# Two attention weights sets and the first relational convolution rearranged in a four-layer graph network

### What is the reference?

```
def gat_layer(x, W, a_s, a_d, b, edge_index, concat):
    h = (x @ W).reshape(n, H, C)
    e = leaky_relu(alpha_s[src] + alpha_d[dst], 0.2)     # alpha_s, alpha_d: h times a_s, a_d
    e = exp(e - segment_max(e, dst)[dst])
    alpha = e / (segment_sum(e, dst)[dst] + EPS)
    return segment_sum(h[src] * alpha, dst) + b

def rgat_conv(x, W, q, k, b, src, dst, etype, heads, out_ch, n_nodes):
    xr = einsum('nd,rdf->rnf', x, W)
    oi = xr[etype, dst]
    oj = xr[etype, src]
    alpha = leaky_relu(oi @ q + oj @ k, 0.2)
    e = exp(alpha - segment_max(alpha, dst)[dst])
    a = e / (segment_sum(e, dst)[dst] + EPS)
    return segment_sum(a * oj, dst) + b                  # per head
```

### What was edited?

- The set-up turns and weighs relation 0 alone; the head loop does relation 1; relation 2's pieces of W are loaded during the last heads and turned and weighed between the steps of the second attention layer's softmax. The greatest count is turned earlier, and two masks later.
- The identity matrix is built once and shared by both blocks; the main block's small first transfers are issued from SyncE's queue.
- In the first relational convolution u and v of all 12 rounds lie in one [128, 192] tile that is turned by 4 transposes of 48 columns at product tile 16; each round then spreads its rows from that. Exponentials of the first tiles are formed from product tile 19 on, and the low halves of the first 4 probability tiles are made by VectorE.
- The two result tiles of a head come after tiles 6 and 9 of the next head, where both came after tile 5; its denominators are read at tile 5. Products of the first head wait for their relation's rows alone. One weight split (pass 39) comes after the last probability tile.
- In the first head, ScalarE splits two weight tiles at other steps.

```diff
-EARLY_R = 2
+EARLY_R = 1
+EARLY_TILES = 4
+HEAD_R = 1
+LAST_R = 2
...
                 if done == 5:
                     acc, w_raw, _ = split_early(early)
                     sp.wait_ge(hot_used, spans[last][1])
-                    for i in range(2, 8):
+                    for i in range(2, EARLY_R * WT_PIECES):
                         load_piece(sp, i)
                     sp.dma_start(acc, x).then_inc(res_in, 16)
-                    for i in range(8, EARLY_R * WT_PIECES):
-                        load_piece(sp, i)
                     for p in range(3):
                         sp.dma_start(w_raw[:, p], weights[0, p]).then_inc(raw_in[p], 16)
                 sp.wait_ge(out16_ready, done + 1)
...
+                if g == 2:
                     pe.wait_ge(most_ready, 1)
-                    pe.wait_ge(mask_dve, NB + 1)
-                    nc.tensor.transpose(ps[0:1, 1, 0, 0:P], most[:], ident_f[:]).then_inc(turned, 1)
+                    pe.wait_ge(mask_act, 1)
+                    nc.tensor.transpose(ps[0:1, 1, 0, 0:P], most[:], ident_f[:]).then_inc(most_turned, 1)
+            pe.wait_ge(flag_ready, 1)
+            turn_mask(1)
+            turn_mask(2)
             for r in range(EARLY_R):
                 pe.wait_ge(wk_copied, r + 1)
                 for k in range(KB):
                     column = 8 * (EARLY_R * k + r)
                     mm = nc.tensor.transpose(ps[:, 0, 0, column:column + 8], wk_rows[:, r, k * P:(k + 1) * P], ident_f[0:8, 0:8])
             mm.then_inc(wk_turned, 1)
+            turn_mask(3)
...
-    return W_AT + 12 * h + s + 2 * max(h - 1, 0) + (2 if h and s > 5 else 0)
+    return W_AT + 12 * h + s + 2 * max(h - 1, 0) + (1 if h and s > 6 else 0) + (1 if h and s > 9 else 0)
...
-            if h and s == 5:
-                items += [(h - 1, None, 0), (h - 1, None, 1)]
+            if h and s in (6, 9):
+                items.append((h - 1, None, s // 9))
...
+            with sp.Fori(6, 30) as j:
+                load_pass(j)
+            sp.wait_ge(prod_done, 4 * 26)
+            for i in range(WT_PIECES):
+                _, t, n = piece_at(i)
+                sp.dma_start(last_raw[:, i], weights[32 + 2 * LAST_R + n, t]).then_inc(last_in, 16)
+            with sp.Fori(30, PASSES) as j:
                 load_pass(j)
...
+                if i < EARLY_TILES:
+                    continue
...
+            pe.wait_ge(last_in, 16 * WT_PIECES)
+            turn_last(0)
+            turn_last(1)
+            pe.wait_ge(acc_added, 70)
+            weigh_last(0)
+            turn_last(2)
             pe.wait_ge(kc_ready, 9)
             turn_source()
+            weigh_last(1)
+            turn_last(3)
             pe.wait_ge(q_ready, 17)
             spread_source()
+            for g in range(2, 5):
+                weigh_last(g)
+                turn_last(g + 2)
             pe.wait_ge(uv_ready, 9)
-            turn_small(uvc[:, 0, 0], 4)
+            turn_small(uvc_of[0], 4)
+            weigh_last(5)
+            turn_last(7)
             pe.wait_ge(q_ready, 18)
             spread_uv()
+            weigh_last(6)
+            turn_last(8)
+            weigh_last(7)
+            weigh_last(8)
+
+            def turn_last_weights():
+
+                pe.wait_ge(wk_hi, 2)
+                for k in range(KB):
...
+            def turn_all_uv():
+                pe.wait_ge(uv_ready, 10)
+                for m in range(NB):
+                    mm = nc.tensor.transpose(ps[0:48, 6, m * P:(m + 1) * P], uvc[:, 48 * m:48 * (m + 1)], ident[:])
+                mm.then_inc(misc_done, 24)
+
+            def spread_one(g, w):
+                v = 2 * g + w
+                return nc.tensor.matmul(ps[:, 6 + g % 2, :], sel[0:48, v:v + 1].to_broadcast([48, P]), alpha[0:48, :],
+                                        start=True, stop=True)
+
+            def spread_v(g):
                 if g >= 2:
                     pe.wait_ge(x_pre, tile_at((g - 2) // REL3, (g - 2) % REL3 * NB + NB - 1) + 1)
-                for m in range(NB):
-                    mm = nc.tensor.transpose(ps[0:4, 6 + g % 2, m * P:(m + 1) * P], uvc[:, g % REL3, g // REL3, m, :], ident[:])
-                mm.then_inc(misc_done, 1)
-
-            def spread_v(g):
-                pe.wait_ge(q_ready, 19 + g)
-                nc.tensor.matmul(ps[:, 6 + g % 2, :], pick[:, 1:2].to_broadcast([4, P]), q_rows, start=True, stop=True).then_inc(misc_done, 1)
+                spread_one(g, 1).then_inc(v_done, 1)
             def spread_u(g):
                 pe.wait_ge(vb_ready, 10 + g)
-                nc.tensor.matmul(ps[:, 6 + g % 2, :], pick[:, 0:1].to_broadcast([4, P]), q_rows, start=True, stop=True).then_inc(u_done, 1)
+                spread_one(g, 0).then_inc(u_done, 1)
             for r in range(REL3):
                 for u in range(8):
@@ -1088,19 +1143,18 @@
                         spread_relation(1)
...
-                    elif t == 20:
-                        pe.wait_ge(uv_ready, 10)
-                        turn_uv(0)
-                    elif t == 21:
+                    elif t == 16:
+                        turn_all_uv()
+                    elif t == 17:
+                        pe.wait_ge(q_ready, 30)
                         spread_v(0)
-                    elif t == 22:
+                    elif t == 18:
                         spread_u(0)
-                        turn_uv(1)
-                    elif t == 23:
                         spread_v(1)
-
...
+                if h == 0:
+                    pe.wait_ge(rows_low, 8 * (r + 1))
+                elif h == 1 and r == 0:
+                    pe.wait_ge(tile_copied, 88)
                 for s in range(NB):
-                    if s == 0 and g + 1 < rounds:
-                        spread_u(g + 1)
-                    elif s == 1 and g + 2 < rounds:
-                        turn_uv(g + 2)
-                    elif s == 3 and g + 2 < rounds:
+                    if s == 0 and g + 2 < rounds:
                         spread_v(g + 2)
+                    elif s == 2 and g + 2 < rounds:
+                        spread_u(g + 2)
                     pe.wait_ge(x_lo, tile_at(h, r * NB + s) + 1)
                     begin, end = r == 0 and s == 0, r == REL3 - 1 and s == NB - 1
                     for a in range(2):
...
+                            if not with_last:
+                                split_high(j_rows + 1, 1)
...
-                    if not with_last:
-                        copy_weights(0, 2)
-                    split_high(j_rows + 3, 1)
-                    if not with_last:
-                        copy_weights(2, 4)
+                    if with_last:
+                        split_high(j_rows + 3, 1)
+                    else:
+                        copy_weights(0, 4)
...
+            copy_weights(0, 2, WT_GROUPS)
             copy_rows(41, 2)
+            copy_weights(2, 7, WT_GROUPS)
             copy_rows(43, 4)
+            copy_weights(7, 8, WT_GROUPS)
             copy_v(44)
...
+                        if s % 4 == 3 and tile // 4 + 2 < REL3 * HEADS1:
+                            copy_v1(tile // 4 + 2)
+                        if (h, s) == (HEADS1 - 1, REL3 * NB - 1):
+                            split_high(39, 1)
...
+                    if t == 16:
+                        act.wait_ge(misc_done, 69)
+                        copy(alpha[0:48, :], ps[0:48, 6, :]).then_inc(q_ready, 12)
+                    elif t == 17 or t == 18:
+                        copy_v1(t - 17)
+                    elif t >= 19:
+                        exp_item(t - 19)
+                        high_item(t - 19)
+            for i in range(5, len(items) + 1):
...
+            def head_denominators(h):
+                dve.wait_ge(p_used, 12 * (h + 1))
+                denominators(ps[:, 4 + h % 2, :])
...
+                    if h and s == 5:
+                        head_denominators(h - 1)
                 else:
-                    if c == 0:
-                        dve.wait_ge(p_used, 12 * (h + 1))
-                        denominators(ps[:, 4 + h % 2, :])
-                        dve.wait_ge(rd_done, 8 + h + 1)
+                    if c == 0 and h == HEADS1 - 1:
+                        head_denominators(h)
...
+                if 2 <= i < EARLY_TILES + 2:
+                    low(W_AT + i - 2, y_ring1[(i - 2) % 3], prob[:, 1, i - 2, :], prob[:, 0, i - 2, :])
```

More of the change, by code:

```diff
@@ L549, in sem @@
             return ctx.enter_context(nc.semaphore(name))
+        with nc.sbuf_tensor("last_raw", [P, WT_PIECES, 2, HW], F32) as last_raw:
+            pass
         cols_x = sb("cols_x", [P, 2, KB, N], F32R)
@@ L579, in graph_layers @@
         uv1 = sb("uv1", [P, 2, REL3, HEADS1, NB], F32)
-        uvc = sb("uvc", [P, REL3, HEADS1, NB, 4], F32)
+        uvc = sb("uvc", [P, REL3 * HEADS1 * NB * 4], F32)
+        uv_parts = uvc[:].rearrange("p (m a h r w) -> p r w a h m", m=NB, a=2, h=HEADS1, r=REL3)
```

(39 more changed lines are left out.)

172 lines of the change are left out of this document (82 added, 90 removed).

### What does the profiler show before the change?

One profiled execution on the slowest core, in us unless ns is written; L12 is line 12 of the kernel. 1 busy time (PEld: TensorE's weight loads), 2 busy tenths in 40 slices (PEclk: granted clock), 3 DMA queues, 4 the chain that ended last, 5 costly groups with the idle time before them and its releaser, 6 DMA issues. The chain is left out here.

```text
span 1947.8 us, 26928 instructions
## 1 busy us (share of the span) xinstructions
PE 1809.3 (93%) x8997; PEld 1512.9 (78%) x8997; DVE 1236.8 (63%) x2166; ACT 720.1 (37%) x1159; POOL 697.6 (36%) x386
## 2 busy tenths in 40 slices
PE   8999898999999999879988798979999999999797
PEld 3444585999999998768966588977777888899776
DVE  9998476878887886667547856664324232453635
ACT  0203634445444444422466634313224223332221
POOL 1666231323323422212776655402233332423311
PEclk9999999999999999979989899979999999999989
DMA  1002632222212321112410022122222222323320
GB/s 20 18 4 75 243 113 81 73 66 90 89 50 88 101 67 59 49 46 102 136 49 1 1 76 71 49 95 61 71 77 81 79 88 72 92 85 101 96 91 33
DMA packets 54199, 143.08 MB, mean 73 GB/s; under 512 B 13780, under 2 KB 13908, under 8 KB 53076
## 3 DMA queue, kind: packets, MB, share of 16 engines
q1 hardware_dynamic: 46898, 107.15, 17.9%
q10 hardware_dynamic: 7202, 34.63, 5.0%
HBM read 129.18 MB, written 12.58 MB: 73 GB/s over the span
## 5 line engine op out<-in xcount | busy, mean ns | idle before, releaser
L737 POOL TENSOR_TENSOR w_pair<-early,w_pair 128x768 fp32r<-128x768 f32 x234 | 445.3, 1932 | 921.1 <-ACT w_pair L1314 921.0
L795 PE MATMUL ps<-w_pair,cols_x 128*128 128x384 f32 x2088 | 376.6, 337 | 0.6 <-DVE al_part L1708 0.6
L795 PEld LDWEIGHTS ps<-w_pair,cols_x 128*128 128x128 f32 x2088 | 363.8, 189 | 5.5 <-issue 2.8
L795 PE MATMUL ps<-w_pair,wide 128*128 128x384 f32 x1872 | 335.3, 339 | 13.1 <-DVE wide L1699 11.7
L795 PEld LDWEIGHTS ps<-w_pair,wide 128*128 128x128 f32 x1872 | 330.8, 191 | 17.5 <-DVE wide L1699 13.0
L1314 ACT ACTIVATE w_pair<-early 128x768 fp32r<-128x768 f32 x234 | 181.4, 840 | 350.5 <-PE ps L795 156.3
L1260 PE MATMUL ps<-wide,w_pair 128*128 128x512 f32 x972 | 226.4, 392 | 2.2 <-DVE wide L1699 2.2
L1260 PEld LDWEIGHTS ps<-wide,w_pair 128*128 128x128 f32 x972 | 182.6, 189 | 40.1 <-DVE wide L1699 2.6
L428 PE MATMUL count_ps<-early,src_hot 128*128 (+1 forms) x816 | 179.9, 383 | 7.7 <-DVE early L348 7.6
L428 PEld LDWEIGHTS count_ps<-early,src_hot 128*128 (+1 forms) x816 | 80.3, 98 | 106.8 <-issue 10.3
L1228 PE MATMUL ps<-prob,wide 128*128 128x512 f32 x588 | 152.5, 400 | 0.0
(11 more groups left out here) (252 smaller groups left out, 2450.1 us busy)
## 6 DMA issues: line engine op xcount, KB each, us to landing
early<-weights SPq DMA_DIRECT2D x240, 384.0 KB, 3.1
multi<-attn ACTq DMA_DIRECT2D x9, 768.0 KB, 4.6
edge_mask<-counts ACTq DMA_DIRECT2D x13, 512.0 KB, 3.3
kept<-early ACTq DMA_DIRECT2D x3, 1536.0 KB, 6.0
multi<-kept ACTq DMA_DIRECT2D x3, 1536.0 KB, 6.8
counts<-out SPq DMA_DIRECT2D x8, 512.0 KB, 2.6
src_hot<-weights SPq DMA_DIRECT2D x10, 384.0 KB, 6.7
edge_mask<-masks ACTq DMA_DIRECT2D x6, 512.0 KB, 3.6
```

Of the source, the lines that this page charges most:

```text
L737: return nc.gpsimd.tensor_tensor(dst, whole, high.bitcast(F32), ALU.subtract)
L795: mm = nc.tensor.matmul(ps[:, m, 0:HW], left[:, a, k, m * P:(m + 1) * P], w_pair[:, slot_of[0], b, k, :], start=(k == 0 and a + b == 0), s ...
```

### How long did it take before?

| | before |
|---|---|
| median of 3 runs | 1947.81 us (1946.78 to 1949.48) |
| the profiled execution, its own time | 1949.55 us |
| its span in the trace | 1947.8 us |
| TensorE matmul (PE) busy | 1809.3 us, 93% |
| TensorE weight load (PEld) busy | 1512.9 us, 78% |
| VectorE (DVE) busy | 1236.8 us, 63% |
| ScalarE (ACT) busy | 720.1 us, 37% |
| GpSimd (POOL) busy | 697.6 us, 36% |
| mean granted TensorE clock | 0.959 of full speed |

### Faster or slower?

Change in run time: -1.6%.

The changed kernel takes 1918.81 us, the median of 4 runs (1915.7 to 1919.87), beside 1948.15 us for the kernel before (4 runs, 1946.78 to 1949.48): a ratio of 0.9844, with a 95% interval of 0.9831 to 0.9856. It is 29.3 us faster. The profiled execution has a span of 1918.1 us, against 1947.8 us.

A forecast was written before the change was run, and what follows sets the result against it. TensorE was taken to bound the kernel, busy 93% of the span. From 1947.8 us, set-up -16, softmax +3 and convolution -24 gave 1910.8; with 4 us allowed for new waits, 1915 us, range 1900 to 1930.

The forecast's parts named there:

- the first relational convolution: First relational convolution: turning u and v all at once, fewer waits and steadier clock were to save 24 us together.
- 7 for the transposes: First relational convolution: turning all at once leaves 4 transposes of 48, about 7 us less.
- 15 of 25.7 us of waits: First relational convolution: of 25.7 us of waits at turning, first spread of u and first sums, 15 us were to go.
- 2 for the clock: First relational convolution: steadier work was to give some 2 us of clock.
- VectorE would keep some waits alive: Middle of the first convolution: VectorE is busy 39.28 of 50 us, so waits at the result tiles shrink but don't vanish.
- 10.4 us of waits: First relational convolution: turning each round's u and v was said to wait 10.4 us, besides costing 8.5 us.
- The set-up: Set-up: 12 us off its end from turning and weighing one relation, 4.3 us from building the identity once; together 16 us.
- its case for a slower kernel: Masks and transfers hold the set-up's end, 14.6 us lie in series in the softmax, VectorE paces the convolution: 1951 us; slower 0.06.
- The softmax stretch: Second attention layer's softmax: 14.6 us of moved work and six small transposes mostly fit 17 us of holes; 3 us added.
- the 4 us allowed for new waits: Whole kernel: 4 us allowed for work that turns into new waits, taking the sum from 1910.8 to 1915 us.

### Why was the prediction right in its sum, and where its steps missed?

**The main cause of the measured outcome** is the first relational convolution: from its first product to that of the next convolution it took 205.82 us in place of 230.07, and these 24.25 us are the largest part of the 29.7 us by which the span shrank. Two of its edits were undone alone. With the exponentials of the first probability tiles after the products again the kernel took 1929.97 us, 11.2 us more than the changed kernel's 1918.81; with each head's two result tiles together again it took 1925.48 us, 6.7 more. In the convolution itself the two cost 10.3 and 7.7 us. If the parts add up, about 6 us are left for turning all of u and v at once and for the smaller edits there, none of which was undone alone; 8.5 us of transposes became 0.6 us.

The forecast had 24 us for this stage: 7 for the transposes, 15 of 25.7 us of waits, and 2 for the clock. Measured were 7.9 for the transposes and 15.5 for the waits (25.7 became 10.2); beside the transposes TensorE's busy time there fell by 0.9 us, at a mean clock of 0.98 after 0.93. This step was right in size, and in its reason that VectorE would keep some waits alive: 5.5 us for VectorE were left. Two of its readings were not right. It put 10.4 us of waits down to turning u and v in each round, and 6.2 us to the first sums. In the timeline of the kernel before these are three waits of 4.58, 5.77 and 6.17 us, one in a head, while VectorE makes the two result tiles of the head before. With the result tiles together again and u and v still turned all at once, waits of 5.16, 6.35 and 4.97 us stood there. So turning at once saved the transposes, and spreading the result tiles cut the waits. The wait of 9.1 us behind the last product is gone in the changed kernel, and one of 6.5 us came back with the exponentials after the products.

**The set-up** was to give 16 us: 12 from the weights that it no longer turns, 4 from the identity. The first product of the head stage (which ends with the last product ahead of the second attention layer's softmax) came 12.45 us earlier. With the weights moved back alone, and with them the old order of masks and flag, it came at 233.75 us, after 224.13, so the move gave 9.6 us here and the rest of the edits 2.8 us; kernels with the same set-up started it between 223.9 and 226.7 us. The step that failed is that the work taken off TensorE (16.5 us) comes off the end: TensorE was done at 209.7 us and then idled 9.2 us, until the stores of the masks and the flag were out. With the weights moved back that wait was 1.1 us. And with 78 tiny transposes behind TensorE's last product of the set-up, which kept it busy for 2.0 us longer, the head stage began at 223.89 us all the same. The block's end had passed to the stores; the forecast had named this only in its case for a slower kernel.

**The softmax stretch**, from there to the first product of the convolution, was to cost 3 us and cost 13.84: 66.01 us after 52.17. This is the step that failed most. The moved work itself did fit into the holes, as was forecast: the first sums stood at 853.92 us, 19.3 us after the last product, where before they came 17.3 us after it. What was missed is the list of another engine. ScalarE had been given a copy that waits for TensorE, ahead of the issue of a 1,536 KB transfer that everything behind it needs; the issue came 11.4 us after ScalarE's last split began, and TensorE stood for 10.8 us. With that copy behind the issues the stretch fell to 56.08 us, and the kernel took 1912.26 us. What then remains is 3.9 us, near the 3 that were forecast. The Trainium skill, on its page "PSUM — Partial Sum Buffer", in the section "Engine vs sequencer instructions", says that ScalarE's queue is strictly first in, first out; by that rule, the trace agrees: nothing of ScalarE ran between 856.4 and 866.7 us.

**Not forecast at all: the first head.** In the first of the 8 attention heads the change also lets ScalarE split two weight tiles at other steps and loads one of the weight passes earlier. Before, ScalarE stood at a split whose weights were queued behind pieces of W, which themselves waited for TensorE, which waited 7.1 us for ScalarE; at another place, the first small transposes, it waited 4.6 us for VectorE. With the old order back alone both waits returned (7.4 and 5.5 us), and the kernel took 1930.32 us, 11.5 more. Neither the forecast sum nor its case for a slower kernel held a term for the head stage, though the list of edits named the two splits.

**Nor the place of the loop.** Taking 78 matrix instructions out of the set-up moved TensorE's head loop in its list of instructions, and in two of its passes TensorE then waited 2.7 and 2.3 us for nothing but its own issue. With 78 tiny transposes put in their place both waits went, the head stage fell from 610.48 to 599.87 us, and the kernel took 1908.12 us, 10.7 less. The two waits are 5.1 us of it. Some 2.5 us more go with the clock: 17 products behind the first wait took 5.60 us at a granted clock of 0.50, and 18 such products 3.31 us in the padded kernel. The rest, some 3 us, is not settled: kernels of identical code in this stretch, all with the two waits, differ by 4 us (606.5 to 610.5).

So moving the third relation's weights didn't pay: with them back alone the kernel took 1906.85 us, 12.0 us less. It gained 9.6 us in the set-up, lost 13.9 in the softmax stretch and 7.2 in the head stage, 5.1 of these in the loop's two waits.

That the forecast of 1915 us came within 4 us of 1918.81 is in good part luck. It was 33 us off the kernel before: 37 us of gain, less 4 us allowed for new waits. Against that the set-up gave 3.5 us too little and the softmax cost 10.8 us too much. This was met by the 4 us allowed, by 3.2 us from the head stage, and by 3.7 us from code that didn't change. The 3.2 us are themselves what was left of a gain of some 11 us in the first head and of the loop's loss, neither of which was priced, and they are fewer than the 4 us by which identical code varies there.

### What carries over to other kernels?

When work is moved into another engine's holes, follow the lists of all engines that serve it: a copy that waits must not stand ahead of the issue of a transfer that others need, and a freed engine only moves a stage's end if it was the last one there. A wait need not be caused by the instruction that it stands before: look at what the engine that ends it was doing. Undo each part of a large change alone, also those that look like housekeeping: here moving the weights was a loss of 12 us inside a gain of 29 us, and a reordering that nobody had priced was worth 11.5 us. When a wait has no releaser but the engine's own issue and stands in a loop, compare the instruction queue's packets between the kernels before looking for a cause in the data flow.

### What did the hardware show that was not expected?

A loop of TensorE's can cost time by where it lies in the list of instructions. With it at one place TensorE waited 2.73 and 2.33 us, one product into the second and the third of the head loop's three passes, and the core fetched 1.28 MB of instructions in 78 packets; 78 instructions further on there was no wait, with 0.98 MB in 60 packets. Of the eight kernels of this study five showed two such waits, of 2.2 to 2.7 us each, and 78 packets; the other three showed none and 60 packets. Behind the 2.73 us the granted clock was 0.50 for 5.4 us, and 17 products took 5.60 us; behind the 2.33 us it was 1.00, and 17 products took 3.11. That the wait brought the clock down is argued from its place, not shown. The Trainium skill, on its page "Runtime: NRT & Kernel Launch", in the section "Instruction fetch mechanics", says that instructions are fetched in blocks of 16 KiB and ahead in sequence, and that a taken branch whose target is outside the window held forces a fetch before execution goes on. By that rule, the trace agrees: 18 packets and 0.30 MB more are about 16 KB a packet, and the two waits stand behind the loop's two returns. That the padding changed which blocks the loop lies in is not shown directly by any view here.
